# Centring the third expert weights, a shorter last norm, and the last expert by blocks of rows

### What is the reference?

```python
x = x + layernorm(conv_mixer(layernorm(x)))       # x is (8, 512, 256)
x = x + layernorm(moe(layernorm(x)))              # layernorm: (v - mean) / sqrt(var + 1e-5), over D = 256

# moe, 16 experts, 64 tokens of each of the 8 sequences for each expert
gate   = silu(einsum('becd,edf->becf', rows, w1))  # f = 512
value  = einsum('becd,edf->becf', rows, w2)
out    = einsum('becf,efd->becd', gate * value, w3) * weight
output = scatter_add(out)                          # into zeros, by token
```

### What was edited?

Three things are changed together. The mean over the 256 outputs is taken from each row of w3 (a sum, a scaling, four additions on VectorE, in place, for each expert), so each row of the sum has mean zero. The last norm uses that: the variance is the sum of squares over 256, two of a tile's four parts on ScalarE and two on VectorE; GpSimd scales it and takes the power; and one VectorE operation for each part multiplies by it and adds x. The last expert's gate and value are computed with the rows on the partitions, 128 rows at a time, so its hidden values are transposed before `down`, and each block of rows is finished in turn. `down` of the expert before comes after the first block. The order of scatters and of the norm's scalars on GpSimd is new as well.

```diff
+        def centre_w3(e, s):
+            dve.wait_ge(w_loaded[s], _landed(e, s, 3))
+            dve.tensor_reduce(w3_sum[s][:, :], raw3[s], AXIS.X, ALU.add).then_inc(w3_summed, 1)
+            dve.wait_ge(w3_summed, 2 * e + 1)
+            dve.tensor_scalar(w3_sum[s][:, :], w3_sum[s][:, :], -1.0 / D, None, ALU.mult).then_inc(w3_summed, 1)
+            dve.wait_ge(w3_summed, 2 * e + 2)
+            for f in range(FB):
+                op = dve.tensor_scalar(raw3[s][:, f, :], raw3[s][:, f, :], w3_sum[s][:, f:f + 1], None, ALU.add)
+            op.then_inc(w3_centred, 1)
...
             hidden(e, 3)
             split_hidden(e, s, 2)
+            if more:
+                centre_w3(e + 1, 1 - s)
             split_hidden(e, s, 3)
             if more and begun:
                 split_rows(e + 1, 1 - s)
...
         def round_w3(e, s):
-            act.wait_ge(w_loaded[s], _landed(e, s, 3))
+            act.wait_ge(w3_centred, e + 1)
...
# TensorE, the end
-        gate_value(E - 1, 1)
-        down_last()
+        last_rows(0)
+        down(E - 2, 0)
+        last_turn(0)
+        for k in range(1, NK):
+            last_rows(k)
+            last_down(k - 1)
+            last_turn(k)
+        last_down(NK - 1)
...
# GpSimd, the end
+        def scalars_fin(b):
+            now = slice(b * NT, (b + 1) * NT)
+            pool.wait_ge(fin_sq_v, b + 1)
+            pool.wait_ge(fin_sq_a, b + 1)
+            pool.tensor_scalar(fin_var[:, now], fin_sq[:, now], 1.0 / D, EPS, ALU.mult, ALU.add).then_inc(fin_vared, 1)
+            pool.wait_ge(fin_vared, b + 1)
+            pool.tensor_tensor(fin_rs[:, now], fin_var[:, now], mhalf[:, :], ALU.pow).then_inc(fin_rstd, 1)
+
+        for k in range(NK):
+            add_rows(E - 2, E % 2, k, rowT[:, E - 2, :], NK * (E - 2) + k + 1)
+        add_rows(E - 1, 1, 0, rowT[:, E - 1, :], NK * (E - 1) + 1)
+        add_rows(E - 1, 1, 1, rowT[:, E - 1, :], NK * (E - 1) + 2)
         scalars_fin(0)
         scalars_fin(1)
+        add_rows(E - 1, 1, 2, rowT[:, E - 1, :], NK * (E - 1) + 3)
+        scalars_fin(2)
+        scalars_fin(3)
+        add_rows(E - 1, 1, 3, rowT[:, E - 1, :], NK * (E - 1) + 4)
+        for b in range(4, B):
+            scalars_fin(b)
...
# ScalarE, the end
+        def squares(b):
+            act.wait_ge(fin_loaded[b], 16)
+            for i in range(SQ_ACT):
+                op = act.activation(square_a[b * SQ_ACT + i], stage[:, b * TILE4 + i * D:b * TILE4 + (i + 1) * D], ACT.Square,
+                                    accum_out=fin_sq[:, b * NT + i:b * NT + i + 1])
+            op.then_inc(fin_sq_a, 1)
+
+        for k in range(1, NK):
+            last_silu_of(k)
+            last_weigh(k - 1)
+            last_round(k)
+            if k == NK - 1:
+                squares(0)
+                squares(1)
+        last_weigh(NK - 1)
+        for b in range(2, B):
+            squares(b)
...
# VectorE, the end
+        def squares(b):
             dve.wait_ge(fin_loaded[b], 16)
+            for i in range(SQ_ACT, NT):
+                part = stage[:, b * TILE4 + i * D:b * TILE4 + (i + 1) * D]
+                op = dve.scalar_tensor_tensor(square_v[b * SQ_V + i - SQ_ACT], part, 1.0, part, ALU.mult, ALU.mult,
+                                              accum_out=fin_sq[:, b * NT + i:b * NT + i + 1])
+            op.then_inc(fin_sq_v, 1)
+
+        def add_x1(b):
+            dve.wait_ge(fin_rstd, b + 1)
             for i in range(NT):
+                part = slice(b * TILE4 + i * D, b * TILE4 + (i + 1) * D)
+                op = dve.scalar_tensor_tensor(stage[:, part], stage[:, part], fin_rs[:, b * NT + i:b * NT + i + 1],
+                                              x_region[:, part], ALU.mult, ALU.add)
+            op.then_inc(fin_added, 1)
+
+        squares(0)
+        squares(1)
+        for b in range(2, B):
+            add_x1(b - 2)
+            squares(b)
+        add_x1(B - 2)
+        add_x1(B - 1)
```

More of the change, by code:

```diff
@@ L44 @@
 NK = B * CAP // P
-LAST_BLOCKS = [(E - 2, 0)] + [x for k in range(1, NK) for x in ((E - 2, k), (E - 1, k - 1))] + [(E - 1, NK - 1)]
 EPS = 1e-5
-FIN_P = 2
+SQ_ACT = 2
 NEG = -3.0e38
@@ L128, in sandwich_kernel @@
     mhalf = sb("mhalf", [P, NT])
-    fin_bn6 = sb("fin_bn6", [P, B * NT, 6])
-    fin_mv = sb("fin_mv", [P, B * NT, 2])
-    fin_scal = [sb(f"fin_scal{k}", [P, B * NT]) for k in range(4)]
+    fin_sq = sb("fin_sq", [P, B * NT])
+    fin_var = sb("fin_var", [P, B * NT])
+    fin_rs = sb("fin_rs", [P, B * NT])
+    w3_sum = [sb(f"w3_sum{s}", [P, FB]) for s in range(2)]
     vare = [[sb(f"vare{s}{k}", [P, NT]) for s in range(2)] for k in range(2)]
@@ L228, in sandwich_kernel @@
     yrow = [sb(f"yrow{s}", [P, NK, D]) for s in range(2)]
+    SQ_V = NT - SQ_ACT
+    square_v = [part[:, f, h * D:(h + 1) * D] for part in (hid_hi[0], hid_lo[0])
+                for f in range(FB) for h in range(T // D)]
+    square_a = [part[:, k, h * D:(h + 1) * D] for part in (w1_hi[0], w1_lo[0], w2_hi[0], w2_lo[0])
+                for k in range(DB) for h in range(DFF // D)]
     ps = ctx.enter_context(nc.psum_tensor("ps", [P, 8, T], F32))
@@ L280, in sandwich_kernel @@
     scattered = [sem(f"scattered{k}") for k in range(NK)]
+    last_gate_mm = sem("last_gate_mm"); last_value_mm = sem("last_value_mm"); last_silu = sem("last_silu"); last_hid = sem("last_hid")
+    last_hT = sem("last_hT"); last_hhi = sem("last_hhi"); last_hlo = sem("last_hlo")
     fin_loaded = [sem(f"fin_loaded{b}") for b in range(B)]
-    fin_bn = sem("fin_bn"); fin_stats = sem("fin_stats"); fin_rstd = sem("fin_rstd"); fin_nmr = sem("fin_nmr"); fin_norm = sem("fin_norm")
-    fin_added_p = sem("fin_added_p"); fin_added_v = sem("fin_added_v")
+    w3_summed = sem("w3_summed"); w3_centred = sem("w3_centred")
+    fin_sq_v = sem("fin_sq_v"); fin_sq_a = sem("fin_sq_a"); fin_vared = sem("fin_vared"); fin_rstd = sem("fin_rstd"); fin_added = sem("fin_added")
     stored = sem("stored")
@@ L446, in _ @@
         sp.wait_ge(w3_lo_ready, E)
+        sp.wait_ge(rT_ready, E)
         for k in range(NK):
@@ L451, in _ @@
         for b in range(B):
-            sp.wait_ge(fin_added_p, b + 1)
-            sp.wait_ge(fin_added_v, b + 1)
+            sp.wait_ge(fin_added, b + 1)
             sp.dma_start(out_v[b], tile[b].rearrange("p (i d) -> p i d", d=D)).then_inc(stored, 16)
@@ L573, in _ @@
         scatter(E - 3, 1)
-        for n, (e, k) in enumerate(LAST_BLOCKS):
-            add_rows(e, e % 2, k, rowT[:, e, :], NK * (E - 2) + n + 1)
         def scalars_fin(b):
[L579 to L592, removed]
+            now = slice(b * NT, (b + 1) * NT)
[8 more added lines that the diff above has]
+        add_rows(E - 1, 1, 1, rowT[:, E - 1, :], NK * (E - 1) + 2)
         scalars_fin(0)
         scalars_fin(1)
-        _pairs(pool, 0, B - 2, finish)
-        add_x1(B - 2)
-        add_x1(B - 1)
+        add_rows(E - 1, 1, 2, rowT[:, E - 1, :], NK * (E - 1) + 3)
[4 more added lines that the diff above has]
+            scalars_fin(b)
     @block.tensor
@@ L882, in down, with last_rows, last_turn, last_down @@
                       down_terms(s, i)).then_inc(y_mm, 1)
[L884 to L893, removed]
+        LE = E - 1
+        def last_rows(k):
+            pe.wait_ge(rlo_ready, E)
+            pe.wait_ge(w12_lo_ready, E)
+            if k < 2:
+                pe.wait_ge(hid_ready, FB * LE - 1 + k)
+            else:
+                pe.wait_ge(last_hid, k - 1)
+            at = slice(k * P, (k + 1) * P)
+            three(ps[:, 2 + 2 * (k % 2), :], [(rT_hi[1][:, c, at], rT_lo[1][:, c, at], w1_hi[1][:, c, :], w1_lo[1][:, c, :])
+                                              for c in range(DB)]).then_inc(last_gate_mm, 1)
+            three(ps[:, 3 + 2 * (k % 2), :], [(rT_hi[1][:, c, at], rT_lo[1][:, c, at], w2_hi[1][:, c, :], w2_lo[1][:, c, :])
+                                              for c in range(DB)]).then_inc(last_value_mm, 1)
+        def last_turn(k):
+            pe.wait_ge(last_hid, k + 1)
+            if k >= 2:
+                pe.wait_ge(last_hlo, k - 1)
+            for f in range(FB):
+                op = pe.transpose(ps[:, k % 2, f * P:(f + 1) * P], hid[k % 2][:, f * P:(f + 1) * P], ident[:, :])
+            op.then_inc(last_hT, 1)
+        def last_down(k):
+            pe.wait_ge(last_hlo, k + 1)
+            pe.wait_ge(w3_lo_ready, E)
+            pe.wait_ge(yrow_ready, NK * (E - 2) + 2 + 2 * k if k < 2 else NK * LE + k - 1)
+            three(ps[:, 6 + k % 2, 0:D], down_terms(1, k)).then_inc(y_mm, 1)
         pe.wait_ge(rowT_ready, 1)
@@ L1134, in _ @@
         _pairs(act, 3, E - 1, expert)
[L1135 to L1148, removed]
@@ L1149, in _, with last_silu_of, last_round @@
-        _pairs(act, 0, B, norm_fin)
+        def last_silu_of(k):
+            act.wait_ge(last_gate_mm, k + 1)
+            if k < 2:
+                act.wait_ge(hid_ready, FB * (E - 1) - 1 + k)
+            else:
+                act.wait_ge(last_hid, k - 1)
```

(45 more changed lines are left out.)

### Where does the old version spend its time?

How to read it: one execution, slowest core, us unless ns; L and a number is a source line. 1 busy time by engine, 2 the same in 40 slices (tenths; PEclk the granted TensorE clock), 3 DMA queues, 4 the chain that set the end, 5 groups by cost and what they waited for, 6 DMA issues and landing times.

```text
span 588.0 us, 10712 instructions
## 1 busy us (share of the span) xinstructions
PE 520.6 (89%) x3670; PEld 461.3 (78%) x3670; DVE 365.2 (62%) x825; ACT 295.6 (50%) x504; POOL 256.0 (44%) x239
## 2 busy tenths in 40 slices
PE   7999899999999996769999999999999999999200
PEld 5788899988788874647888989888999888899200
DVE  5987435349899995954854456655455655453394
ACT  3555545444455542524655554655555665544064
POOL 1334000002222221546076666676666676633676
PEclk9999999999999998798999999999999999999755
DMA  9471698523434336116365566765566675413875
GB/s 241 135 166 33 151 254 234 157 73 101 125 116 135 123 117 222 65 46 196 118 157 118 115 163 165 178 161 117 110 164 162 177 169 116 102 23 37 174 246 205
DMA packets 64643, 83.33 MB, mean 142 GB/s; under 512 B 9824, under 2 KB 51680, under 8 KB 63584
## 3 DMA queue, kind: packets, MB, share of 16 engines
q1 hardware_dynamic: 51648, 65.30, 36.7%
q0 software_dynamic: 12288, 16.79, 16.2%
q10 hardware_dynamic: 672, 0.79, 0.5%
HBM read 60.44 MB, written 21.36 MB: 139 GB/s over the span
## 4 chain that ended last, share of the span: by engine, by line
PE 67%; issue 12%; DVE 10%; POOL 5%; DMA 3%; ACT 1%; SPq 1%; POOLq 0%; ACTq 0%; DVEq 0%
PE ps L610 51%; PE ps L720 9%; POOL rstd L477 3%; PE ps L856 2%; DVE bn L1160 1%; PE ps L755 1%; DVE fin_bn L1525 1%; DMA ffn_sum<-yrow,rowT 1%; DMA x_region<-in_L_attn_x 1%; DVE idx L1341 1%; DVE fin_scal L1535 1%; DMA x_region<-zeros 1%; PE ps L620 1%; DVE zw L1339 1%; PE ps L774 1%
## 5 line engine op out<-in xcount | busy, mean ns | idle before, releaser
L1489 DVE TENSOR_TENSOR hid<-ps,silu 128x512 f32<-128x512 f32 x64 | 44.3, 692 | 114.6 <-PE ps L610 101.8
L477 POOL TENSOR_TENSOR rstd<-vare,mhalf 128x2 f32<-128x2 f32 (+1 forms) x40 | 30.4, 760 | 191.8 <-DVE vare L1173 191.8
L610 PE MATMUL ps<-rT_hi,w_hi 128*128 128x512 f32 x256 | 100.7, 394 | 1.4 <-DVE rT_lo L1479 1.4
L610 PE MATMUL ps<-rT_lo,w_hi 128*128 128x512 f32 x256 | 100.3, 392 | 0.0
L610 PE MATMUL ps<-rT_hi,w_lo 128*128 128x512 f32 x256 | 100.1, 391 | 0.0
L556 POOL DMA_INDIRECT ffn_sum<-yrow,sidx x48 | 78.0, 1625 | 46.9 <-ACT yrow L1104 39.5
L610 PE MATMUL ps<-w_hi,hid_hi 128*128 128x256 f32 x256 | 73.6, 287 | 0.0
L610 PE MATMUL ps<-w_lo,hid_hi 128*128 128x256 f32 x256 | 72.4, 283 | 0.0
L610 PE MATMUL ps<-w_hi,hid_lo 128*128 128x256 f32 x256 | 72.4, 283 | 0.0
L1090 ACT ACTIVATE silu<-ps 128x512 f32<-128x512 f32 x64 | 38.3, 599 | 54.4 <-PE ps L610 54.4
L548 POOL DMA_INDIRECT stage<-ffn_tokens,gidx x48 | 53.8, 1120 | 21.1 <-issue 11.0
(11 more groups left out here) (160 smaller groups left out, 975.4 us busy)
## 6 DMA issues: line engine op xcount, KB each, us to landing
stage<-in_L_ffn_w SPq DMA_DIRECT2D x48, 512.0 KB, 5.1
x_region<-hankel_rows SPq DMA_DIRECT2D x16, 512.0 KB, 5.1
x_region<-in_L_attn_x SPq DMA_DIRECT2D x8, 512.0 KB, 4.3
x_region<-hankel_rows SPq DMA_DIRECT2D x32, 128.0 KB, 5.6
zw<-in_L_attn_x SPq DMA_DIRECT2D x16, 256.0 KB, 2.6
ffn_sum<-zeros SPq DMA_DIRECT2D x16, 256.0 KB, 2.5
ffn_tokens<-zw SPq DMA_DIRECT2D x16, 256.0 KB, 2.2
stage<-ffn_sum SPq DMA_DIRECT2D x8, 512.0 KB, 5.7
```

The costliest lines, as they stand in the source:

```text
L477: pool.tensor_tensor(rstd[k][s][:, 0:n], vare[k][s][:, 0:n], mhalf[:, 0:n], ALU.pow).then_inc(rstd_done, 1)
L610: op = pe.matmul(o, a, m, start=n == 0, stop=n == len(todo) - 1)
L1489: dve.tensor_tensor(hid[f % 2][:, :], ps[:, 3 + 2 * (f % 2), :], silu[f % 2][:, :], ALU.mult).then_inc(hid_ready, 1)
```

### What were the times without the change?

| | before |
|---|---|
| time, median of 3 runs | 592.49 us (592.15 to 593.11) |
| time of the profiled execution | 589.82 us |
| its span | 588.0 us |
| PE busy | 520.6 us (89%) |
| DVE busy | 365.2 us (62%) |
| ACT busy | 295.6 us (50%) |
| POOL busy | 256.0 us (44%) |
| PE busy, 360 to 400 us | 40.00 of 40 us |
| DVE busy, 360 to 400 us | 22.97 us |
| DVE busy, 400 to 440 us | 19.85 us |
| PE busy, 550 to 588 us | 0 |
| DVE busy, 560 to 570 us | 8.90 of 10 us |

### Faster or slower?

| | before | with the change |
|---|---|---|
| time, median of 4 runs | 592.8 us (592.15 to 594.6) | 584.19 us (583.8 to 586.61) |
| time of the profiled execution | 589.82 us | 583.8 us |
| its span | 588.0 us | 582.0 us |

The account below looks back on a forecast made before the run. The experts' loop was taken as bound by TensorE, the last 35 us as VectorE, ScalarE and GpSimd handing tiles round. 10 us off the end less 1 us for the loop gave 9 us: 583.5 us, range 578 to 588.5.

Parts of the forecast that it names:

- Centring fits under the matmuls: Experts' loop: 2.6 us more VectorE work per expert fits ahead of the split, 0.2 us to spare; 1 us lost overall.
- The way to slower that was named: Experts' loop: the split misses its slot by 1 us in each of 14 experts, tail gives 9 us; 598 us, slower 0.10.
- The end of the matmuls and the first tile: Last expert: matmuls end some 3.5 us later, at about 550.5; first tile loaded at about 548 rather than 552.28 us.
- GpSimd's order holds back the last scatters: Kernel's end: scalars of tiles 0 to 3 between the last scatters put the last at about 559 rather than 555.72 us.
- The rate of the norm: Last norm on VectorE: two squares and four fused operations of 0.44 us, 2.7 us a tile, against 3.9 before.
- from the last addition to the end: Kernel's end: last store taken as 3.5 us, as before, so additions ending at 574.5 rather than 584.5 us save 10 us.

### Why was the prediction right, and where it was not?

The kernel before took 592.8 us. Predicted were 583.5 us (578 to 588.5), measured 584.19 us. The time was met, but not by the forecast's own sum. The profiles give the change 6.0 us where 9 were forecast, mainly since the stores behind the last addition took 3 us more than before; the timed runs give it 8.4, 2.4 us more than the profiles, from a cause that no step had forecast. That the two nearly cancel is luck, as far as the runs show.

What made the kernel faster is the short norm. Before the change the kernel ended with VectorE going through eight tiles, most of them at 3.27 us each (statistics, aggregation, two small operations, half of an addition). With centred weights a tile costs VectorE 2.28 us, and ScalarE's scaling and GpSimd's half of the addition are gone. With this part alone, and the last expert as it was, the kernel took 586.72 us against 593.75, and the time from the last expert's transposes to the end fell from 69.95 to 62.7 us; with the whole change it is 62.6. How this divides between the fewer operations and an engine less beside VectorE was not timed.

**Centring fits under the matmuls: right.** The step was that 2.6 us more of VectorE work for each expert just fit ahead of the split that TensorE waits for, with 0.2 us to spare and 1 us lost in the loop. TensorE went from expert to expert in 17.54 us in both kernels. 0.8 us were to spare, more than forecast: the centring took 2.5 us, and in the kernel before VectorE had waited for ScalarE, 0.2 us ahead of the last hidden split and 0.23 us ahead of the split of the rows, and these waits are gone. 1.2 us were lost, all in the second expert, where no down projection covers the centring: ScalarE waits 2.48 us for the centred w3 with the silu behind it, and TensorE idles. In a kernel with the new last expert but no centring that expert took 17.2 us, as in the kernel before; with centring it took 18.4. The way to slower that was named, a missed slot of 1 us in each of 14 experts, did not come: the thirteen steps from expert to expert behind this one took 228.0 us in both kernels.

**The end of the matmuls and the first tile: right.** Forecast were matmuls that end 3.5 us later and a first tile at 548 us instead of 552.28. Counted from the transposes of the last expert's rows, the last block is weighed 3.55 us later (552.02 less 519.39 us, before 547.13 less 518.05), and the first pair of tiles is asked for 3.7 us earlier (25.0 us after the transposes rather than 28.7).

**GpSimd's order holds back the last scatters: right, and the largest thing that was left.** Forecast was a last scatter at 559 us, the last rows loaded at 568 and the last addition ended at 574.5; measured were 560.33, 569.1 and 575.53, 1.0 to 1.3 us later, about what the second expert lost. With the two scatters put ahead of the scalars (and ScalarE's last weighing ahead of its first squares, which did not make it earlier), the last scatter began 6.9 us earlier and the kernel took 581.1 us, 0.9793 of the kernel before. So the blocks of rows, worth 3.75 us by themselves (589.3 us against 593.75 with the old norm), gave nothing in the change because the scalars took their place in line. The last loads show it: they are issued 45.6 us after the transposes in the kernel before, 45.4 in the change, 45.4 with the short norm alone, and 38.1 with the scatters put first. The later last scatter of the change did no harm against before, as it landed in 4.4 us and not in 7.9.

**The rate of the norm: mis-sized, without effect.** 2.7 us a tile were forecast from 0.44 us for each of six operations; they took 0.35 for a square and 0.40 for an addition when they follow each other, 2.28 us in all. In the change the norm waits for the loads, so this hardly counted.

**The step that failed: from the last addition to the end.** The forecast took 3.5 us for the last store, as before, and so 10 us off the end. It took 6.5 us (575.53 to 582.0), and the end became 7.35 us shorter, not 10. All eight stores of 0.5 MB stand behind the last loads on one queue, as they did before; that queue is free at 565.7 us, and 4.2 MB of stores and 1 MB of loads then kept the DMA engines busy for 0.96 of the time from 566 to 582 us, where it was 0.66 from 566 to 588 us before. A faster norm moves the stores together and turns an engine's line into a DMA line; the forecast asked only which engine is last. With three of the stores placed ahead of the last scatter's loads, the time behind the last addition was 3.4 us, as short as before the change, but the last scatter took 7.5 us to land instead of 4.4, and nothing was gained.

**Why the time came out all the same.** By the profiles the change is worth 6.0 us, 7.35 less the 1.35 by which the last transposes came later, where 9 were forecast; the timed runs say 8.4, with an interval from 6.3 to 10.5. The profiled execution of the kernel before was one of its fastest, 589.82 us against a median of 592.8, and that of the change near its median. The profiles place such differences ahead of the loop and at its start, where the granted clock differs: the first transposes of the loop start between 272.9 and 276.5 us in the four kernels with centring, and at 272.8 and 275.7 us in the two without. Whether the change has a part in what the timed runs add was not tested and stays open.

### What carries over to other kernels?

Work moved under a busy engine's matmuls is free only where the instruction behind it has slack, and each place of the loop has its own: the first iteration, which lacks its neighbour's work, is the one to check. An in-order engine that serves both the producer and the consumer of the last transfers should first issue all that other stages wait for. When a last stage is made faster, count the bytes that it must still store against the DMA rate before counting its engines.

### What did the runs show of the hardware?

- SyncE's plain transfers and GpSimd's scatters share what serves them: at the end of the change a scatter of 128 rows landed in 4.4 us, with 1 MB of loads issued by SyncE ahead of it, and in 7.5 us with 1.5 MB of stores besides, issued from 0.9 us ahead of it to 1.3 us behind. It need not be stores: in the kernel before the last scatter took 7.9 us, with 2 MB of loads issued from 1.4 us ahead of it and no store in flight. The Trainium skill says so in "DMA: Bandwidth & Descriptors", section "Issuing engines are not separate DMA queues": DMAs started by scalar, sync or gpsimd run on the same 16 engines and interleave. The trace agrees.
- A VectorE operation on 128x4 elements took 0.17 us, and 0.97 us in each tile of the old norm where GpSimd was adding. In the kernel before:

```profile
564.17 1.26 POOL L588 TENSOR_TENSOR stage<-stage,x_region  x1
...
564.48 0.97 DVE L1535 TENSOR_SCALAR fin_scal<-fin_mv 128x4 f32<-128x4 f32 x1
```

  It ends at 565.45 us, 0.02 us after GpSimd's addition (565.43). This is 0.8 of the 3.27 us a tile. By these rows a good part of what the short norm saves is that GpSimd no longer adds beside VectorE; no kernel was timed with that part alone. The Trainium skill's "GPSIMD Engine Reference", section "Specifications", has GpSimd's SBUF interfaces shared with VectorE, with contention when VectorE runs in a two-port perf mode or reads two inputs from SBUF. The trace agrees as to the contention; which mode this operation ran in, it does not show.
- Stores from SBUF to DRAM in transfers of 0.5 MB ran at 382 to 389 GB/s for some 11 us at the end of the change.
